# Splitting a fourth adjacency tile of layer 1, moving layer 2's coarse products one block later, and two reorderings

**Profile.** How to read it: one execution, slowest core, us unless ns; L and a number is a source line. 1 busy time by engine, 2 the same in 40 slices (tenths; PEclk the granted TensorE clock), 3 DMA queues, 4 the chain that set the end, 5 groups by cost and what they waited for, 6 DMA issues and landing times.

```text
span 93.4 us, 1620 instructions; the slowest of 8 cores (92.7 to 93.4 us)
## 1 busy us (share of the span) xinstructions
PE 84.9 (91%) x486; PEld 66.7 (71%) x486; DVE 73.5 (79%) x248; ACT 53.9 (58%) x124; POOL 31.2 (33%) x60
## 2 busy tenths in 40 slices
PE   3999989999999999999999968679999979999940
PEld 3577377587864659887988747459989949878930
DVE  5735839999997997898879986967919997785691
ACT  0092987456960748858687853472548799652110
POOL 0053319000006605637567694824000430620000
PEclk9999999589999999999999999999999999999999
DMA  1979999999881000000000000000000000000033
GB/s 37 206 236 313 223 299 347 352 339 315 188 202 60 0 0 0 4 0 0 0 7 0 0 0 4 0 4 7 0 0 0 0 0 0 7 0 0 0 112 112
DMA packets 4550, 7.88 MB, mean 84 GB/s; under 512 B 406, under 2 KB 2875, under 8 KB 4542
## 3 DMA queue, kind: packets, MB, share of 16 engines
q1 hardware_dynamic: 3694, 7.37, 27.1%
q10 hardware_dynamic: 848, 0.41, 2.1%
HBM read 7.25 MB, written 0.52 MB: 83 GB/s over the span
## 4 chain that ended last, share of the span: by engine, by line
PE 71%; DMA 12%; DVE 9%; SPq 2%; ACT 2%; issue 2%; ACTq 0%
DMA raw<-in_adjT 12%; PE acc L260 9%; PE mlp L367 8%; PE acc L251 6%; PE acc L254 6%; PE acc L252 5%; PE acc L386 5%; PE acc L394 4%; PE acc L383 3%; PE turn L357 3%; PE acc L275 3%; DVE adjL L761 2%; PE hid L251 2%; PE turn L318 2%; PE hid L254 2%; DVE w L1091 2%
## 5 line engine op out<-in xcount | busy, mean ns | idle before, releaser
L1148 POOL TENSOR_TENSOR rs<-ve,power 128x2 f32<-128x2 f32 (+3 forms) x7 | 6.5, 926 | 29.1 <-DVE ve L796 15.9
L251 PE MATMUL acc<-adjH,v2H 128*128 128x256 f32 (+1 forms) x30 | 11.4, 380 | 0.7 <-ACT v2H L632 0.7
L260 PE MATMUL acc<-raw,h 128*128 128x512 f32 x20 | 10.7, 651 | 0.4 <-DMA raw<-in_adjT 0.3
L254 PE MATMUL acc<-adjH,v2L 128*128 128x256 f32 (+1 forms) x30 | 10.2, 341 | 0.0
L252 PE MATMUL acc<-adjL,v2H 128*128 128x256 f32 (+1 forms) x30 | 10.0, 333 | 0.0
L584 ACT ACTIVATE adjH<-raw 128x1024 fp32r<-128x1024 f32 x8 | 8.4, 1045 | 2.7 <-DMA raw<-in_adjT 2.7
L761 DVE TENSOR_TENSOR adjL<-raw,adjH 128x1024 fp32r<-128x1024 f32 x8 | 9.7, 1215 | 0.0
L247 PE MATMUL turn<-still 128*128 128x512 f32 x22 | 7.8, 508 | 1.4 <-DVE still L811 1.4
L386 PE MATMUL acc<-adjH,v2L 128*128 128x256 f32 (+1 forms) x24 | 6.8, 336 | 2.4 <-DVE v2L L963 2.4
L367 PEld LDWEIGHTS mlp<-weights,sT 128*128 128x128 f32 x64 | 7.9, 191 | 1.4 <-ACT sT L694 1.2
L367 PE MATMUL mlp<-weights,sT 128*128 128x128 f32 x64 | 8.6, 278 | 0.0
(11 more groups left out here) (195 smaller groups left out, 213.8 us busy)
## 6 DMA issues: line engine op xcount, KB each, us to landing
raw<-in_adjT SPq DMA_DIRECT2D x8, 512.0 KB, 14.1
w<-in_w SPq DMA_DIRECT2D x2, 640.0 KB, 10.5
weights<-in_weights SPq DMA_DIRECT2D x1, 448.0 KB, 18.6
out<-w SPq DMA_DIRECT2D x3, 128.0 KB, 1.8
x<-in_x ACTq DMA_DIRECT2D x1, 256.0 KB, 3.1
w<-in_L_gnn_W SPq DMA_DIRECT2D x1, 256.0 KB, 15.7
rows<-in_rows SPq DMA_DIRECT2D x1, 256.0 KB, 17.7
x<-in_x SPq DMA_DIRECT2D x1, 192.0 KB, 4.3
```

The lines of the kernel that those rows point to most:

```text
L251: mm(dst, sH, mH, start=start, stop=False)
L254: return mm(dst, sL, mH, start=False, stop=stop)
L260: last = mm(acc1[g][:, :], blk(h1, j), half(raw[:, j, :], g), start=j == ORDER[0], stop=j == ORDER[-1])
L1148: return gp.tensor_tensor(dst, src, power[0:dst.shape[0], 0:n], ALU.pow)
```

**Old kernel.**

| | before |
|---|---|
| time, median of 3 runs (lowest to highest) | 96.3 us (96.24 to 97.37) |
| the profiled execution's own time | 95.23 us |
| its span, slowest core (all cores) | 93.4 us (92.7 to 93.4) |
| TensorE matmul busy | 84.9 us (91%) |
| VectorE busy | 73.5 us (79%) |
| ScalarE busy | 53.9 us (58%) |
| GpSimd busy | 31.2 us (33%) |
| granted clock of the cores | 0.982 to 1.000 |

**Reference program.**

```python
h = maximum(_layernorm(x), 0); x = x + L0(h, adj)   # five small groups of the first 25 nodes
h = maximum(_layernorm(x), 0)                        # layer 1
agg = epsilon * h + adj @ h
t = silu(_rmsnorm(agg @ W1 + b1, rms_weight)); x = x + (t @ W2 + b2)
h = maximum(_layernorm(x), 0)                        # layer 2
xn = layernorm(h) * gamma + beta
x = x + softplus(xn @ W_self + (I - s_out * adj * s_in) @ xn @ W_neigh)
h = maximum(_layernorm(x), 0)                        # layer 3
x = x + relu((d * adj * d) @ (h @ W.T + b))
```

**Change tried.** Tile 6 becomes a fourth split tile of layer 1; its column halves stand before and after tile 0's first half, where tile 5's stood. ScalarE makes adjH of tile 6 before that of tile 2, and VectorE makes adjL of tile 6 in layer 1, right behind layer 0's end, instead of at the end of the block pipeline. The two additions of `b2` to `x` go from GpSimd to VectorE. In the block pipeline, block k of 5 to 7 multiplies `a2_main(0, k - 4)` instead of `k - 3`. In layer 3, all halves come ahead of the pairs of tile 4, and the pairs (2, 6) and (2, 7) come behind the first two output products.

```diff
-SPLIT = [3, 4, 5]
-HIGHS = [1, 3, 4, 5, 2, 6, 7, 0]
-LOWS = [3, 4, 5, 0, 1, 2, 6, 7]
+SPLIT = [3, 4, 5, 6]
+HIGHS = [1, 3, 4, 5, 6, 2, 7, 0]
+LOWS = [3, 4, 5, 6, 0, 1, 2, 7]
...
             a1_split(4)
-            for j in (6, 7):
-                a1_tile(j, 0)
-                a1_tile(j, 1)
-            a1_split(5, (0,))
+            a1_tile(7, 0)
+            a1_tile(7, 1)
+            a1_split(5)
+            a1_split(6, (0,))
             eps_tile(0)
             a1_tile(0, 0)
-            a1_split(5, (1,))
+            a1_split(6, (1,))
             a1_tile(0, 1)
...
                 if k >= 5:
-                    a2_main(0, k - 3)
+                    a2_main(0, k - 4)
                     a2_fine(0, [(0, 3, 4)[k - 5]], False)
                 second(k)
-                if k < 5:
-                    a2_main(0, k - 3)
+                if k == 4:
+                    a2_main(0, 0)
                 xn_turn(k - 3)
...
+            a2_main(0, 4)
             a2_main(0, 5)
...
-            for j in (4, 5):
+            for j in (4, 5, 6, 7):
                 a3_half(j)
             a3_pair(2, 4)
             a3_pair(3, 4)
-            for j in (6, 7):
-                a3_half(j)
-            for j in (5, 6, 7):
-                a3_pair(2, j)
+            a3_pair(2, 5)
             output_weights(0)
             output_weights(1)
+            a3_pair(2, 6)
+            a3_pair(2, 7)
             a3_pair(3, 5)
...
-            for j in (5, 2, 6):
+            for j in (5, 6, 2):
                 split_hi(j)
...
             v.tensor_copy(fold[:, D - 1:], beta).then_inc(fold_done, 1)
+
+            dve.wait_ge(l1_b2_in, 16)
+            dve.wait_ge(h1_done, NB - 1)
+            v.tensor_tensor(by_block(x[:, D:]), by_block(x[:, D:]), over(b2bc, NB - 1), ALU.add).then_inc(x_b2, 1)
             dve.wait_ge(l0_c1, 1)
...
             split_lo(5)
             ln1_shift_of([0], 2)
+            split_lo(6)
             dve.wait_ge(w1_hi, 1)
...
             agg_low(1)
+            dve.wait_ge(h1_done, NB)
+            v.tensor_tensor(blk(x, 0), blk(x, 0), b2bc, ALU.add).then_inc(x_b2, 1)
             split_lo(0)
...
-            split_lo(6)
             v2_low(NB - 1)
             split_lo(7)
...
-            pool.wait_ge(l1_b2_in, 16)
-            pool.wait_ge(h1_done, NB - 1)
-            gp.tensor_tensor(by_block(x[:, D:]), by_block(x[:, D:]), over(b2bc, NB - 1), ALU.add).then_inc(x_b2, 1)
             pool.wait_ge(ln1_var, 3)
             pw(rs1[:, 0:1], ve1[:, 0:1], 1).then_inc(ln1_pow, 1)
-
-            pool.wait_ge(h1_done, NB)
-            gp.tensor_tensor(blk(x, 0), blk(x, 0), b2bc, ALU.add).then_inc(x_b2, 1)
```

**Estimate beforehand.** It took TensorE to bound most of the span, with the change acting where TensorE and VectorE take turns. +1.2 +0.1 -1.4 -0.4 = -0.5 us gave 95.8 us, range 94.9 to 97.3 us.

**Effect.** Slower: a run takes 2.6% more time than it did.

| | before | after |
|---|---|---|
| time, median (lowest to highest) | 96.84 us (96.24 to 97.62), 4 runs | 98.09 us (97.92 to 98.66), 4 runs |
| the profiled execution's own time | 95.23 us | 98.06 us |
| its spans, fastest to slowest core | 92.7 to 93.4 us | 93.1 to 95.9 us |
| granted clock of the cores | 0.982 to 1.000 | 0.955 to 1.000 |

The ratio is 1.0255, with a 95% interval of 1.0198 to 1.0312: the kernel became slower, clear of the noise, though the interval does not settle whether by more than 2%. On another chip, in the later experiments, the same pair gave 1.0275 (1.0176 to 1.0374). The ratios leave out runs that a low clock lengthened, while the medians hold all runs, so the two differ: 98.09 over 96.84 us alone would be 1.013. The prediction was 95.8 us with a range of 94.9 to 97.3 us, so it missed on the side it had called unlikely.

A forecast was written before the change was run, and what follows sets the result against it.

The forecast's parts named there:

- the side it had called unlikely: Whole kernel: slower by over 2%, chance 0.06, against 0.88 for within 2%.
- layer 3: Layer 3: first output products about 0.7 us earlier, last one still ends TensorE's unchanged work; -0.4 us.
- the gain in the blocks: Blocks 5 to 7: v2L is there a block later; 1.4 of TensorE's 2.4 us of waits saved, -1.4 us.
- The longer path: Layer 1: the fourth split moves the end of the aggregation about 1.2 us later.
- the second reason: Layer 1: without plain tile 6, TensorE's wait on adjL grows to some 2.4 us, with the split form behind it.
- the strongest way to the other side: TensorE's longer idle in layer 1 lowers the clock, or VectorE gives back nothing in the blocks: 97.4 us; no separate chance.
- adjL of tile 6 left the end of the pipeline: End of the block pipeline: adjL of tile 6 is gone from there, named beside the 1.4 us, no size of its own.
- Moving b2: Layer 1: shorter fold against VectorE's own addition (about 1 us), given 0; second addition near the first block, +0.1 us.

**Why the prediction was wrong.**

It said 95.8 us, 0.5 us under the 96.3 us that three runs of the kernel before had given; the kernel took 98.09 us beside 96.84 us, with a ratio of 1.0255. Three steps failed: the low clock behind TensorE's longer wait was left out of the sum, layer 3 was given the wrong sign, and the gain in the blocks was put too high.

**The main cause is the fourth split tile.** With it undone and everything else of the change kept, the kernel took 96.49 us where the kernel before took 96.99 us; with it alone, 98.17 us beside the same 96.99 us. It works in two ways.

**The longer path was forecast, and its size was right; of the two reasons given for it, one held.** The prediction said +1.2 us: the new adjL (a tile's low part, 1.22 us of VectorE) would delay the low part of the sums that the first hidden product needs, and TensorE, without the plain products of tile 6 to fill its wait, would have split products behind the wait. From layer 0's end to the first hidden product the kernel before needs 7.59 us, the kernel after 8.90 us, and the kernel with the fourth split alone 8.90 us: +1.3 us. The traces give it to the second reason. In both kernels tile 5's split products start 4.06 us behind layer 0's end. Behind that start TensorE now has six more split products of 0.23 us and a pause of 0.3 us until the adjL of tile 6 is there, less a pause of 0.4 us that is gone. The low part of the sums runs on VectorE from 33.67 to 34.35, while the first hidden product already starts at 33.85; it does not wait for it.

**The clock was left out of the sum.** The prediction saw that TensorE's wait for adjL of tile 5 would grow to some 2.4 us, and it named a lower clock behind it, but only as the strongest way to the other side, and gave it no term. TensorE waited 1.4 to 2.45 us there on cores without an early low clock. Of the 24 profiled cores of the kernels with this wait open (twice the kernel after, once the fourth split alone) eleven waited 1.99 to 2.45 us; six of these ran at half clock for about 3.4 us, beginning at once or up to 1.4 us behind the wait, and took 1.0 to 1.5 us longer from layer 0's end to the end of the span than undisturbed cores of the same profile. Behind the shorter waits none did. In the 40 profiled cores of kernels without it (before, fourth split undone, layer 3's order alone, and twice the wait filled with products of zeros) none did either. The metric is the slowest of eight cores, so what happens to one core in four would touch some nine runs in ten (an estimate from six of 24, as if the cores were independent). In 7 of the 10 runs of the kernel after, the slowest core had a mean clock near 0.98; in the kernel before this was so in 1 of 25 runs, and with the wait filled in 1 of 10. Over all runs on the same chip 22 of 48 cores of the kernel after had such a mean clock, with a median span of 95.3 us against 93.2 us for those at full clock; some of them had their low stretch early instead. The loss falls mostly on cores that are late already: five of the six cores had begun layer 0's end at 25.49 us or later. Of two cores of one profile, the one with a wait of 2.45 us and a span of 96.3 us had begun it at 26.63, an undisturbed one with a span of 93.0 us at 24.73. The Trainium skill says in "TensorE: Matmul & The Clock Gate", section "HAM oscillation", that a wait for data between groups of products can throttle the engine again, so that the next group starts cold. The trace agrees: granted clock 1.00 before the wait of 2.44 us, 0.50 behind it; but behind five of the eleven waits of 1.99 us and more it stayed at 1.00.

**Layer 3 had the wrong sign.** The prediction gave -0.4 us for the reordered pairs: the first outputs come 0.7 us earlier, and the last output product ends the same work. The first half is right. What was overlooked is the third output product, which needs a copy by ScalarE that cannot start before pair (2, 7) is done. In the old order the first two output products and one pair stood between pair (2, 7) and the third output product; in the new one only the pair, 0.35 us of products. The copy now starts at 87.20 and the product at 87.63. With this order alone VectorE waits 0.29 and 0.57 us between the outputs where it had run through, and an undisturbed core needs 68.1 us from layer 0's end to the end of the span, against 67.7 before: +0.4 us. The time of that kernel, 96.90 us beside 96.99 us, is too noisy to show it.

**The gain in the blocks was over-estimated.** Multiplying layer 2's coarse products a block later was to take back 1.4 of the 2.4 us that TensorE waited for v2L, a low part made by VectorE. The waits went to 0.2 us, but from the first hidden product to layer 2's last copy the kernel needs 39.57 us against 40.64: -1.07 us. Once v2L no longer held TensorE, the activation of the hidden block did, for 1.1 us: it stood on ScalarE behind a chain of norms on VectorE and GpSimd, with GpSimd's degree power of 1.61 us in it. Removing a wait exposed the next one. That adjL of tile 6 left the end of the pipeline brought nothing: with the fourth split alone, the span behind the first hidden product stays at 60.1 us.

**Moving b2 cost nothing.** The prediction had +0.1 us. The fold on VectorE fell from 2.11 to 0.34 us once GpSimd's addition was no longer beside it (before, it took 2.11 and 2.04 us on the two cores on which it began during that addition, and 0.33 or 0.34 us on the other six). VectorE's own addition took 1.08 us, and with the fourth split undone the first hidden product stands at 7.60 us behind layer 0's end, as before. The Trainium skill says in "GPSIMD Engine Reference", section "Specifications", that GpSimd's SBUF interfaces are shared with VectorE and that this brings contention with some of its instructions; the fold's two durations, 2.11 and 0.34 us, agree.

So from layer 0's end to the end of the span an undisturbed core goes by +1.3, -1.07 and +0.4 us, together +0.6 us, where the prediction had -0.5. By their whole spans such cores differ less, 93.2 against 93.0 us over the runs on one chip. The rest of the loss is put down to the clock on the slowest cores, by the counts above, and to 0.3 us that lie outside the span (below). How much of the time is the clock's is not shown: with the wait filled, no core fell behind it, but the median was 97.97 us against 98.18 us, and the ratios to the kernel before, 1.0105 (0.9988 to 1.0222) and 1.0275 (1.0176 to 1.0374), overlap.

**What to carry to other kernels.**

When a change makes one engine wait longer, cost what follows the wait too: if TensorE stands for some 2 us ahead of critical products, as here, price those products at half clock on a few of the cores, and where the slowest of eight cores counts, expect that price in most runs. Work that fills a wait is worth keeping even where another form of it is cheaper: the plain float32 tile 6 cost TensorE more time (about 1.8 us against 1.4 us of split products), but time in which it would have stood. Before moving a producer later and its consumer's neighbours earlier, list what each consumer needs through a copy on another engine, and keep enough work between the two.

**What the runs showed of the hardware that was not expected.**

- A stretch at half clock of about 3 us early in the kernel (16 to 20 us) is almost free: the kernel before has one on two cores, with spans of 93.1 and 93.4 us. One of about 7 us is not: with layer 3's order alone, core 1 was at 0.50 from 15 to 22 us, VectorE waited 1.56 us for layer 0's last products, and its span was 94.9 us against 93.5 us on an undisturbed core. Such cores occur with every version, the kernel before among them (26 of 200 cores with a mean clock under 0.97), and they make its own time vary from 95.22 to 101.17 us.
- Not every wait of the same length is followed by a low clock: behind 2.42 and 2.31 us two cores of the kernel after kept full clock, as did three cores of the fourth split alone behind 2.01 and 2.02 us, while one core of it lost it behind 1.99 us. What decides between them stays open.
- The time less the slowest core's span is 1.75 to 1.87 us in every run of the kernel before, of the fourth split alone, of the one with it undone and of layer 3's order alone, but 2.09 to 2.18 us in every run of the kernel after and of the filled one. These 0.3 us of the loss lie outside the first and last instruction; no run here isolates what brings them.
